# A macaron block on one core: the facts store moves to another queue, gathers go ahead of scatters, the last combine is split between engines

## The chip, the cores and the metric

One core of a Trainium2 chip runs the kernel. The metric is device time in microseconds (us). Of the kernel before, 3 runs gave a median of 585.57 us (585.29 to 586.35). The profile comes from one more execution, which took 586.56 us itself; its recorded span, from the first to the last instruction, is 584.8 us.

## The reference

x has 4 x 256 = 1,024 tokens of 256 floats. The block is a feed-forward, an attention, and the same feed-forward again, with the same weights:

```
x = x + 0.5 * ffn(layernorm(x))
x = x + attention(layernorm(x))          # 32 heads of 8, rotary, banded bias, offset softmax
x = x + 0.5 * ffn(layernorm(x))

ffn(x):   scores = softmax(x @ gate_w.T)                 # 64 experts
          w, i = top_k(scores, 6)                        # 6 choices a token
          each expert takes its first 32 tokens          # capacity 32
          y = silu(buf @ w_gate) * (buf @ w_up) @ w_down # per expert, 256 -> 176 -> 256
          out = sum over the 6 choices of y * w          # tokens past capacity add nothing
          out += silu(x @ sw_gate) * (x @ sw_up) @ sw_down   # shared part, 352 wide
```

All arithmetic is float32.

## The kernel before

The tokens lie in 8 tiles of 128. `feed_forward` (L298) is called twice, the first time with `first` true, and `attention` stands between. Each engine has its own instruction stream, written out by hand, with semaphores between them; SP, ACT and POOL can also issue transfers, each on a queue of its own.

**One feed-forward stage** runs in three parts. (1) Routing. TensorE makes the logits (L741) and pieces of the shared part (`shared_up`, L754); ScalarE writes the exponentials (L523) and the ranks (L529) into the tile `facts`; VectorE sorts out which token sits in which of the 64 x 32 expert slots and writes `gather_index` (L628). The normed tokens go to the table `token_rows` in HBM by 8 transfers of 128 KB (L392), and the 516 KB of facts follow by one transfer that ScalarE issues on its own queue (L533). (2) The expert loop over 16 chunks of 4 experts (128 slots). A gather (L480) brings a chunk's 128 rows of 1,540 bytes (0.197 MB) from `token_rows`; TensorE turns them (`rows_in`, L801), multiplies (`up`, L817), turns the hidden rows (`hidden`, L826 and L827) and multiplies again (`down`, L838 and L843); ScalarE applies silu (L550) and the weight of each slot (L557, the tile `y`); a scatter (L492) writes the 128 rows of y (0.131 MB) to `choice_table` in HBM, 6 rows a token. (3) The combine. 8 transfers of 768 KB (L439) bring the six choices of each tile back, and they are summed onto x.

**Order of the loop.** TensorE issues up(n), down(n-1), rows_in(n+1), hidden(n). After hidden(0) comes `shared_down(0)` (L763), after hidden(1), hidden(2) and hidden(3) one `shared_up` each, and after hidden(4) `shared_down(1)`. A shared_up is 8 matmuls of 512 columns, a shared_down 24 of 256. VectorE adds the first shared half to x (`shared_add`, L646) at the end of its turn 1, and makes the products `sh_hT` (L638) at the end of turns 2 to 4. POOL issues gathers 0 to 3, and then for each n scatter(n), which waits for y(n), and gather(n+4), which waits for rows_in(n) to have emptied its buffer.

**The weights** come in chunks of 2.16 MB (1,408 + 512 + 192 KB, three transfers each on SP's queue, L280 to L282) into a ring of 8 slots: load(n) for n of 8 and more waits for down(n-8). In the first stage SP issues load 0 and 1, the 8 stores of normed tokens, load 2, the zeros of `choice_table` (`zero_table`, L294, 8 transfers of 768 KB) and loads 3 to 7. Before the second stage, during attention, chunks 0 to 3 and the zeros have been loaded already; it begins with the 8 stores and loads 4 to 7.

**The combine before.** For each tile POOL adds choice 5 to choice 4 (L504) and x to that (L506), while VectorE adds choices 2 and 3 onto 0 and 1 in one instruction of 512 columns (L712), then 1 onto 0 (L715), and then POOL's part (L718). In the first stage the norm of the attention follows tile by tile on VectorE; in the last, SP stores each tile to the output (L444).

## Time and profile before

| what | value |
|---|---|
| median of 3 runs | 585.57 us |
| the profiled execution itself | 586.56 us |
| its span | 584.8 us |
| first stage | about 0 to 208 us |
| attention | about 208 to 408 us |
| second stage | 408.8 to 584.8 us |
| busy: TensorE, VectorE, ScalarE, POOL | 433.1, 313.5, 224.3, 131.3 us |
| moved by transfers | 117.05 MB, 200 GB/s in the mean |

Times of rows count from the span's start. PE is the TensorE matmul, PEld its weight load, DVE the VectorE, ACT the ScalarE, and a name with q behind it (SPq, ACTq) is the issuing sequencer of that engine. PEclk is the granted TensorE clock as a share of full speed: 1.00 is 2.4 GHz, 0.50 is 1.2 GHz. In a row of an instruction, the bracket says how long its engine had been idle and what ended the wait.

### The profile page before, as it was taken

Reading aid. Unit: us, or ns where it says so; the run is one execution under the profiler, and the core shown is the slowest. Engines: PE = TensorE matmul, PEld = TensorE weight load, DVE = VectorE, ACT = ScalarE, POOL = GpSimd, SP = SyncE. Lnnn points to the kernel's source line nnn. Section 1 sums busy time; section 2 is a strip of 40 time slices with the busy share of each in tenths; the row PEclk is TensorE's granted clock in tenths of the full one; section 3 lists DMA queues with packets and bytes.
Section 4 is the critical chain, followed back from the end, with each engine's and each line's share of the span. In section 5 each row is a group of like instructions: output and inputs, shape, how many; then the busy total and the mean of one; then the engine's idle time right before and its main releaser. Section 6 shows DMA issues by size and latency. Waiting matters only on the chain. (4 is left out here: it accounts for less than half of the span.)

```text
span 584.8 us, 10669 instructions
## 1 busy us (share of the span) xinstructions
PE 433.1 (74%) x3248; PEld 248.9 (43%) x3248; DVE 313.5 (54%) x1323; ACT 224.3 (38%) x607; POOL 131.3 (22%) x243
## 2 busy tenths in 40 slices
PE   2964887966807959999999999966953887976800
PEld 2722433522304536666666666644711532622300
DVE  5352213333449965888888888857441213232448
ACT  1320011111204556988888888855320011111200
POOL 1002112233454420111111111000002112233455
PEclk9986888987957975999999999999685878887955
DMA  8999999997472069980020000000893366697275
GB/s 253 333 363 388 329 352 356 354 346 271 146 319 121 0 240 357 361 284 1 0 72 2 0 0 1 0 2 0 291 362 102 135 207 199 241 370 262 74 296 216
DMA packets 39178, 117.05 MB, mean 200 GB/s; under 512 B 4482, under 2 KB 24036, under 8 KB 34532
## 3 DMA queue, kind: packets, MB, share of 16 engines
q1 hardware_dynamic: 33476, 105.02, 51.0%
q0 software_dynamic: 3584, 10.51, 5.4%
q10 hardware_dynamic: 2080, 1.06, 0.7%
q8 instruction: 19, 0.31, 0.2%
q14 instruction: 19, 0.16, 0.1%
HBM read 95.58 MB, written 20.98 MB: 199 GB/s over the span
## 5 line engine op out<-in xcount | busy, mean ns | idle before, releaser
L1178 PE MATMUL bank<-ident,at_probs 128*128 128x128 f32 x384 | 65.8, 292 | 7.1 <-ACT at_probsT L1032 4.2
L492 POOL DMA_INDIRECT choice_table<-ff_y,ff_scatter_index x32 | 32.4, 1012 | 155.1 <-ACT ff_y L557 155.1
L1043 ACT ACTIVATE at_probs<-scratch,at_neg_max 128x256 f32<-128x256 f32 x128 | 63.3, 494 | 0.0
L676 DVE TENSOR_TENSOR ff_h<-bank,ff_gsilu 128x176 f32<-128x176 f32 x32 | 10.9, 341 | 97.3 <-ACT ff_gsilu L550 97.3
L1167 PE MATMUL bank<-at_qkT 32*128 32x256 f32 (+1 forms) x512 | 61.3, 365 | 2.0 <-DVE at_neg_max L1108 2.0
L550 ACT ACTIVATE ff_gsilu<-bank 128x176 f32<-128x176 f32 x32 | 10.1, 317 | 134.3 <-PE bank L817 134.3
L1108 DVE CUSTOM_DVE_ANT_0 scratch<-bank,at_bias,at_neg_offset 128x256 f32<-128x256 f32 x128 | 61.4, 480 | 0.1
L1041 ACT ACTIVATE at_probs<-scratch,at_neg_max 128x128 f32<-128x128 f32 x128 | 50.4, 394 | 27.6 <-DVE at_neg_max L1108 24.8
L1178 PEld LDWEIGHTS bank<-ident,at_probs 128*128 128x128 f32 x384 | 41.4, 144 | 38.7 <-DVE at_probsT L1076 14.3
L1106 DVE CUSTOM_DVE_ANT_0 scratch<-bank,at_bias,at_neg_offset 128x128 f32<-128x128 f32 x128 | 44.7, 349 | 24.4 <-issue 19.2
L480 POOL DMA_INDIRECT ff_xg<-token_rows,ff_gather_index x32 | 33.1, 1034 | 104.3 <-DMA token_rows<-ff_facts 95.1
L653 DVE COPY ff_xgT<-bank 128x256 f32<-128x256 f32 x32 | 13.6, 424 | 68.5 <-PE bank L801 68.5
L754 PE MATMUL bank<-xnT,sh_gate 128*128 128x512 f32 (+1 forms) x48 | 36.9, 910 | 13.3 <-DVE ff_sh_hT L638 7.7
L801 PE MATMUL bank<-ident,ff_xg 128*128 128x128 f32 x64 | 15.8, 333 | 40.2 <-DMA ff_xg<-token_rows,ff_gather_index 40.2
L1167 PEld LDWEIGHTS bank<-at_qkT 32*128 32x128 f32 x512 | 34.8, 196 | 14.4 <-issue 12.0
L1076 DVE COPY at_probsT<-bank 128x384 f32<-128x384 f32 x64 | 35.5, 555 | 1.5 <-PE bank L1178 1.5
L958 POOL COPY xn<-at_heads_out 128x64 f32 (+1 forms) x32 | 7.6, 236 | 107.0 <-DVE at_heads_out L1089 107.0
L801 PEld LDWEIGHTS bank<-ident,ff_xg 128*128 128x128 f32 x64 | 7.0, 154 | 56.3 <-DMA ff_xg<-token_rows,ff_gather_index 43.8
L817 PE MATMUL bank<-w_wide,ff_xgT 128*32 128x352 f32 x256 | 29.0, 576 | 1.3 <-DVE ff_xgT L653 1.0
L540 ACT ACTIVATE ff_sh_silu<-bank 128x512 f32<-128x512 f32 (+1 forms) x12 | 6.9, 594 | 60.1 <-PE bank L754 60.1
L763 PE MATMUL bank<-sh_down,ff_sh_hT 128*128 128x256 f32 (+1 forms) x96 | 27.3, 452 | 3.5 <-DVE ff_sh_hT L638 3.5
L1032 ACT COPY at_probsT<-bank 128x384 f32<-128x384 f32 x64 | 29.3, 458 | 1.1 <-PE bank L1178 1.1
(164 smaller groups left out, 784.8 us busy)
## 6 DMA issues: line engine op xcount, KB each, us to landing
w_wide<-in_w_gu SPq DMA_DIRECT2D x16, 1408.0 KB, 11.3
choice_table<-zeros SPq DMA_DIRECT2D x16, 768.0 KB, 10.1
scratch<-in_w_gu SPq DMA_DIRECT2D x8, 1408.0 KB, 11.4
ff_w_wide<-in_w_gu SPq DMA_DIRECT2D x8, 1408.0 KB, 15.9
w_wide<-in_w_lo SPq DMA_DIRECT2D x16, 512.0 KB, 11.9
scratch<-choice_table SPq DMA_DIRECT2D x8, 768.0 KB, 6.5
ff_w_wide<-choice_table SPq DMA_DIRECT2D x8, 768.0 KB, 11.8
scratch<-in_w_lo SPq DMA_DIRECT2D x8, 512.0 KB, 12.3
```

What stands on the lines that cost most here:

```text
L480: pool.indirect_dma_start(out=xg[n % AHEAD][:, :], out_offset=None, in_=w.rows, in_offset=bass.IndirectOffsetOnAxis(ap=gather_index[:, n:n ...
L492: pool.indirect_dma_start(out=w.table, out_offset=bass.IndirectOffsetOnAxis(ap=scatter_index[:, n:n + 1], axis=0), in_=y[:, n % YBUFS, :], ...
L754: ins = pe.matmul(to[0:SH[part], :], weights[:, c, cols], m.xnT[:, c, half * 512:half * 512 + 512], start=(c == 0), stop=(c == KC - 1))
L817: ins = pe.matmul(gu_banks[par][rows, 0:2 * I], xgT[:, par, c * P + e * CAP:c * P + (e + 1) * CAP], wgu[:, e, c, :], start=(c == 0), stop= ...
L1032: act.copy(probsT[:, (2 * p + 1) % 8, :], probs_banks[1][:, 0:P + S]).then_inc(pT_act, 1)
L1041: act.activation(probs[:, k, 0:P], neg_scores[:, k % 4, 0:P], ACT.Exp, bias=neg_max[:, k, 0:1], scale=-1.0).then_inc(exp_done, 1)
L1043: act.activation(probs[:, k, P:P + S], neg_scores[:, k % 4, P:P + S], ACT.Exp, bias=neg_max[:, k, 1:2], scale=-1.0).then_inc(exp_done, 1)
L1076: vec.tensor_copy(probsT[:, 2 * p % 8, :], probs_banks[0][:, 0:P + S]).then_inc(pT_vec, 1)
L1106: vec.tensor_tensor_reduce(neg_scores[:, k % 4, 0:P], scores[:, 0:P], tiles[:, P:2 * P], -1.0, off, ALU.add, ALU.min, neg_max[:, k, 0:1]). ...
L1108: vec.tensor_tensor_reduce(neg_scores[:, k % 4, P:P + S], scores[:, P:P + S], tiles, -1.0, off, ALU.add, ALU.min, neg_max[:, k, 1:2]).then ...
L1167: ins = pe.matmul(score_banks[g][:, 0:P] if tile == 0 else score_banks[g][:, P:P + S], qkT[rows, q2, tile, 0, :], qkT[rows, q2, 0, 1, :] i ...
L1178: ins = pe.transpose(probs_banks[a][:, j * P:j * P + P], probs[:, (2 * p + a) % 8, j * P:j * P + P], m.ident[:, :])
```

## The change

- The facts transfer is issued by SP instead of ScalarE. In the first stage it stands behind load 2 and ahead of the zeros and loads 3 to 7; in the second behind loads 4 and 5 and ahead of loads 6 and 7. SP waits there for the facts.
- On POOL, in turn n, gather(n+4) comes first and then scatter(n-1).
- The second half of the shared part moves in the loop: the three shared_ups go behind hidden(5), hidden(7) and hidden(9), and shared_down(1) behind hidden(11). VectorE's first shared_add moves from turn 1 to turn 0, its second from turn 6 to turn 12; ScalarE's silus and VectorE's products go to turns 6, 8 and 10.
- POOL takes no part in the combine any more. In the first stage VectorE does all of it in four instructions a tile (768 columns, then three of 256). In the last, TensorE sums choices 2 to 5 into PSUM by four matmuls with the identity, and VectorE does three adds of 256 columns a tile.

```diff
@@ sync
             for t in range(NT):
                 store_xn(t)
+            early_loads = range(2, 3) if first else range(KEPT, KEPT + 2)
+            for n in early_loads:
+                load(n)
+            sp.wait_ge(rsum_ready, 1)
+            sp.wait_ge(rank_ready, 1)
+            sp.wait_ge(expl_ready, NT)
+            sp.dma_start(row_tiles[:, :, DM:ROW], facts[:, :, :]).then_inc(facts_stored, 16)
             if first:
-                load(2)
                 zero_table(sp, w, m, range(NT), table_zeroed)
-                for n in range(3, RING):
-                    load(n)
-            else:
-                for n in range(KEPT, RING):
-                    load(n)
+            for n in range(early_loads.stop, RING):
+                load(n)
@@ gpsimd
-            for n in range(AHEAD):
-                gather(n)
-            for n in range(NC):
+            def scatter(n):
                 pool.wait_ge(y_ready, n + 1)
                 pool.wait_ge(scatter_ready, n + 1)
...
+            for n in range(AHEAD):
+                gather(n)
+            for n in range(NC):
                 if n + AHEAD < NC:
                     gather(n + AHEAD)
-            pool.wait_ge(sh_added, 4)
-            for t in range(NT):
-                pool.wait_ge(choices_loaded[t], 16)
-                fifth, sixth = (choice_rows[t][:, k * DM:(k + 1) * DM] for k in (4, 5))
-                pool.tensor_tensor(fifth, fifth, sixth, ALU.add).then_inc(last_pair_ready, 1)
-                pool.wait_ge(last_pair_ready, t + 1)
-                pool.tensor_tensor(fifth, fifth, m.x[:, t, :], ALU.add).then_inc(last_x_ready, 1)
+                if n > 0:
+                    scatter(n - 1)
+            scatter(NC - 1)
@@ scalar
-            act.wait_ge(rsum_ready, 1)
-            act.wait_ge(rank_ready, 1)
-            act.wait_ge(expl_ready, NT)
-            act.dma_start(row_tiles[:, :, DM:ROW], facts[:, :, :]).then_inc(facts_stored, 16)
...
-                if 1 <= n <= 3:
-                    shared_silu(2 + n)
+                if n in (6, 8, 10):
+                    shared_silu(n // 2)
@@ vector
-                if n == 1:
+                if n == 0:
                     shared_add(0)
-                if 2 <= n <= 4:
-                    shared_hidden(1 + n)
-                if n == 6:
+                if n in (6, 8, 10):
+                    shared_hidden(n // 2)
+                if n == 12:
                     shared_add(1)
...
-                vec.tensor_tensor(rows[:, 0:2 * DM], rows[:, 0:2 * DM], rows[:, 2 * DM:4 * DM], ALU.add)\
+                if last:
+                    vec.tensor_tensor(rows[:, 0:DM], rows[:, 0:DM], rows[:, DM:2 * DM], ALU.add).then_inc(total_ready, 1)
+                    vec.wait_ge(total_ready, t + 1)
+                    vec.tensor_tensor(rows[:, 0:DM], rows[:, 0:DM], m.x[:, t, :], ALU.add).then_inc(third_ready, 1)
+                    vec.wait_ge(third_ready, t + 1)
+                    vec.wait_ge(four_psum, t + 1)
+                    vec.tensor_tensor(m.x[:, t, :], bank[t % 4][:, 0:DM], rows[:, 0:DM], ALU.add).then_inc(x_ready, 1)
+                    continue
+                vec.tensor_tensor(rows[:, 0:3 * DM], rows[:, 0:3 * DM], rows[:, 3 * DM:6 * DM], ALU.add)\
                    .then_inc(threes_ready, 1)
                 vec.wait_ge(threes_ready, t + 1)
+                vec.tensor_tensor(m.x[:, t, :], m.x[:, t, :], rows[:, 2 * DM:3 * DM], ALU.add).then_inc(third_ready, 1)
                 vec.tensor_tensor(rows[:, 0:DM], rows[:, 0:DM], rows[:, DM:2 * DM], ALU.add).then_inc(total_ready, 1)
+                vec.wait_ge(third_ready, t + 1)
                 vec.wait_ge(total_ready, t + 1)
-                vec.wait_ge(last_x_ready, t + 1)
-                vec.tensor_tensor(m.x[:, t, :], rows[:, 0:DM], rows[:, 4 * DM:5 * DM], ALU.add).then_inc(x_ready, 1)
+                vec.tensor_tensor(m.x[:, t, :], m.x[:, t, :], rows[:, 0:DM], ALU.add).then_inc(x_ready, 1)
@@ tensor
-                if 1 <= n <= 3:
-                    shared_up(2 + n)
-                if n == 4:
+                if n in (5, 7, 9):
+                    shared_up((n + 1) // 2)
+                if n == 11:
                     shared_down(1)
             down(NC - 1)
+            if last:
+                for t in range(NT):
+                    pe.wait_ge(choices_loaded[t], 16)
+                    if t >= 4:
+                        pe.wait_ge(x_ready, t - 3)
+                    for k in range(2, TOPK):
+                        ins = pe.matmul(bank[t % 4][:, 0:DM], m.ident[:, :], choice_rows[t][:, k * DM:(k + 1) * DM],
+                                        start=(k == 2), stop=(k == TOPK - 1))
+                    ins.then_inc(four_psum, 1)
```

## Rows read from the trace of the kernel before

**Rows 1.** Busy time by stretch; behind the engines PEclk, DMA share, GB/s.

```profile
0.00:32.00 32.00, 19.66 (x71) 14.67 (x72) 14.71 (x74) 7.89 (x23) 2.16 (x15) 1.00 0.95 301
32.00:142.00 110.00, 78.86 (x507) 37.19 (x509) 30.48 (x132) 13.55 (x29) 24.86 (x24) 0.82 1.03 354
408.80:427.00 18.20, 16.88 (x63) 11.66 (x63) 8.78 (x39) 6.10 (x21) 0.00 (x0) 0.72 0.88 294
...
444.50:558.50 114.00, 87.97 (x664) 40.44 (x664) 33.29 (x152) 14.43 (x35) 32.52 (x32) 0.83 0.57 199
558.50:584.80 26.30, 0.00 (x0) 0.00 (x0) 18.53 (x24) 0.00 (x0) 14.26 (x16) 0.50 0.73 279
```

**Rows 2.** Timeline around the facts, both stages: start us, us, engine, line.

```profile
23.01 23.96 SPq L294 DMA_DIRECT2D choice_table<-zeros  x8
...
33.64 0.40 ACTq L533 DMA_DIRECT2D token_rows<-ff_facts  x1
...
426.30 0.38 ACTq L533 DMA_DIRECT2D token_rows<-ff_facts  x1
...
429.62 0.17 DVE L628 TENSOR_SCALAR ff_gather_index<-bank 128x16 uint32<-128x16 f32 x1 [0.38 <-PE bank L789]
...
444.52 1.09 POOL L480 DMA_INDIRECT ff_xg<-token_rows,ff_gather_index  x1 [54.10 <-DMA token_rows<-ff_facts]
...
447.78 0.69 PE L801 MATMUL bank<-ident,ff_xg 128*128 128x128 f32 x2 [12.97 <-DMA ff_xg<-token_rows,ff_gather_index]
```

**Rows 3.** The chain of waits, second stage, the shared part: start us, us, what.

```profile
421.94 3.44 PE bank L754 x8
...
453.47 5.39 PE bank L763 x24
...
464.81 6.44 PE bank L754 x8
```

**Rows 4.** Waits of the second stage: us in total, times, longest.

```profile
PE bank L801 <- DMA ff_xg<-token_rows,ff_gather_index: 21.7, 3, 13.0
```

**Rows 5.** DMA issues of the page: KB where known, us to landing.

```profile
token_rows<-ff_facts ACTq DMA_DIRECT2D x2, 516.0 KB, 13.6
...
ff_xg<-token_rows,ff_gather_index POOLq DMA_INDIRECT x32, 7.5
choice_table<-ff_y,ff_scatter_index POOLq DMA_INDIRECT x32, 6.2
```

**Rows 6.** Timeline of the expert loops: the last y's, load 8, two turns of up.

```profile
159.41 0.47 ACT L557 ACTIVATE ff_y<-bank,ff_slot_weight 128x256 f32<-128x256 f32 x1 [2.05 <-PE bank L843]
...
461.26 0.33 SPq L280 DMA_DIRECT2D w_wide<-in_w_gu  x1
...
507.48 1.42 PE L817 MATMUL bank<-ff_w_wide,ff_xgT 128*32 128x352 f32 x16
...
510.77 1.42 PE L817 MATMUL bank<-ff_w_wide,ff_xgT 128*32 128x352 f32 x16
...
554.85 0.47 ACT L557 ACTIVATE ff_y<-bank,ff_slot_weight 128x256 f32<-128x256 f32 x1 [2.05 <-PE bank L843]
```

**Rows 7.** Timeline of the last combine, and four matmuls of 512 columns.

```profile
558.55 2.00 SPq L439 DMA_DIRECT2D scratch<-choice_table  x4
...
576.57 0.72 POOL L504 TENSOR_TENSOR ff_w_wide<-ff_w_wide 128x256 f32<-128x256 f32 x1 [0.26 <-DMA ff_w_wide<-choice_table]
...
582.24 0.42 DVE L718 TENSOR_TENSOR x<-ff_w_wide 128x256 f32<-128x256 f32 x1
...
180.31 3.56 PE L252 MATMUL bank<-scratch,xnT 128*128 128x512 f32 x4
```

**Rows 8.** Timeline of the first combine on VectorE: tile 0, tile 4, what follows.

```profile
167.45 0.69 DVE L712 TENSOR_TENSOR scratch<-scratch 128x512 f32<-128x512 f32 x1 [9.37 <-DMA scratch<-choice_table]
...
182.80 0.68 DVE L712 TENSOR_TENSOR ff_w_wide<-ff_w_wide 128x512 f32<-128x512 f32 x1
...
193.41 0.42 DVE L197 TENSOR_TENSOR w_wide<-w_wide,rope_sin 128x256 f32<-128x256 f32 x1
```

More of the change, by code:

```diff
@@ L357, in feed_forward @@
          sh_up_psum, sh_silu_ready, sh_hT_ready, sh_y_psum, sh_added, xgT_psum, xgT_ready, gu_psum, silu_ready,
-         h_ready, hT_psum, hT_ready, y_psum, y_ready, last_pair_ready, last_x_ready, threes_ready, total_ready,
+         h_ready, hT_psum, hT_ready, y_psum, y_ready, four_psum, threes_ready, third_ready, total_ready,
          x_ready, out_stored, qkv_psum, qkv_copied, sin_done, cos_done, qk_ready, pad_ready, staged) = [
@@ L365, in feed_forward @@
                  "sh_up_psum sh_silu_ready sh_hT_ready sh_y_psum sh_added xgT_psum xgT_ready gu_psum silu_ready "
-                 "h_ready hT_psum hT_ready y_psum y_ready last_pair_ready last_x_ready threes_ready total_ready "
+                 "h_ready hT_psum hT_ready y_psum y_ready four_psum threes_ready third_ready total_ready "
                  "x_ready out_stored qkv_psum qkv_copied sin_done cos_done qk_ready pad_ready staged").split()]
```

## The prediction

> **What bounds the kernel now.** I read first the busy time by stretch, because the two feed-forward stages share their code but not their limit. From 32 to 142 us the transfer engines are busy all the time at 354 GB/s; in the loop of the second stage their share is 0.57 at 199 GB/s, and TensorE, though busy 88 of 114 us, has a granted clock of 0.83 [rows 1]. So the first loop is bound by bytes and the second is not. Next the timeline around the facts. They are issued at 426.30 on ScalarE's queue, the first gather starts at 444.52, and TensorE begins the loop at 447.78 after 12.97 us of idling; the gather index had been there since 429.8 [rows 2]. Only the facts were late. Then the chain of waits: the same eight matmuls of a shared_up take 3.44 us in one place and 6.44 in another [rows 3], a factor of nearly two, which is that of the two clock levels, 2.4 and 1.2 GHz; the 6.44 follow a pause in which TensorE waited for VectorE. Last the waits: TensorE stood still three times for a gather, 21.7 us, of which the first is 13.0 [rows 4]. A gather takes 7.5 us to land [rows 5], while the turns of the loop come every 3.29 us when nothing is late (507.48 to 510.77) [rows 6].
>
> **Part 1, facts in the second stage.** On SP the facts stand behind the 8 stores (1.05 MB) and loads 4 and 5 (4.33 MB). That is 5.38 MB, and by 427.0 the transfers had moved 18.2 us x 294 GB/s = 5.35 MB [rows 1], so SP's queue is empty just when the facts are ready. Alone they should land in some 4 us: the upper end is 13.6, the median under load [rows 5], the lower 2.15, the last store of 128 KB (part 4), and an empty queue is nearer to the lower one. That is about 430.5, together with the index. SP pays one issue of 0.4 us, and loads 6 and 7, six issues, go out behind it some 10 us later than now; up(6) needs them more than 30 us on. These loads now share the engines with gather 0, so I give it 6.5 us instead of the 3.3 seen here (444.52 to 447.78 [rows 2]). The loop begins at 437.1 instead of 447.8: **gain 10.7** (8 to 13).
>
> **Part 2, the loop of the second stage.** Before, it took from 447.78 to the last y at 555.32, 107.5 us [rows 2, 6]. After, I follow TensorE from the loop's start t0. Up to hidden(1) nothing changes: 464.81 less the 2.78 us of waiting is t0 + 14.3. VectorE's first shared_add now runs beside up(1), so that wait is gone. Then up(15) comes 13 turns of 3.29, three shared_ups and one shared_down later; with TensorE never idle I take the full-clock prices 3.44 and 5.39 [rows 3]: 14.3 + 42.8 + 10.3 + 5.4 = t0 + 72.8. The other limit is bytes: load 8 goes out when down(0) is done (461.26 [rows 6], t0 + 13.5), and behind it come 8 loads of 2.16 MB, 10 gathers of 0.197 and 14 scatters of 0.131, 21.1 MB, at 354 GB/s 59.6 us, with 2 us of landing t0 + 75. So bytes and matmuls meet, and bytes win by two. From up(15) to the last y is 5.5 us at full clock in the trace: t0 + 80.5. **Gain 27.0**.
>
> That holds only if no gather is late. Gather(n+4) used to follow y(n), a turn and a half before rows_in(n+4) had no other work left; now it goes out when rows_in(n) and scatter(n-2) are through, one turn and about 4 us earlier. At 3.29 us a turn the lead grows from 5 to some 12 us, against landings of 7.5. The price on POOL is that scatter(n-1) stands behind gather(n+4) and its waits; a y buffer has four turns, 13 us, to be emptied, and a scatter lands in 6.2 [rows 5]. The moved products and silus (0.7 and 0.6 us a turn) lie beside 3.44 us of TensorE. Bounds: if the shared_ups stay at 6.44 and a few waits remain, 15; if the transfers run a tenth faster, 30.
>
> **Part 3, the first stage.** SP now stops behind load 2 until the facts are ready at 33.64 [rows 2]. What it has issued by then, 9.8 MB, is moved at about 32.5 (32 us x 301 GB/s = 9.6 MB [rows 1]). Behind the wait stand the zeros (8 transfers that took SP 24 us to issue [rows 2]) and loads 3 to 7, so the engines idle for some 3 us. Gathers start earlier, but chunks from 3 on wait for bytes. Until load 15 the old run moved another 110 us x 354 GB/s = 38.9 MB; the new one moves 1.1 MB more, since gathers and scatters are no longer left behind: 32 + 3 + 40.0/0.354 = 148. After that one turn is left, some 7 us at a mixed clock: last y at 155 instead of 159.9 [rows 6]. **Gain 4.9** (-3, if only the idling counts, to 10).
>
> **Part 4, the last combine.** The choices are issued at 558.55 and the last tile lands at about 576.5; VectorE ends at 582.66, the span at 584.8, so the store takes 2.15 [rows 1, 7]. POOL's removal takes away what delays VectorE, and transfers bound the rest: after the last landing come four matmuls, one add and the store. Four matmuls of 512 columns take 3.56 us [rows 7], so four of 256 take 1.8; the clock stands at 0.50 in this stretch [rows 1], and I keep it there. The add from PSUM is not in these rows; I take 0.42, that of 256 columns [rows 7], with twice that as its upper end. 576.5 + 0.1 + 1.8 + 0.5 + 2.15 = 581.1: **gain 3.6** (2 to 4.5). VectorE waits for TensorE with the next tile's adds behind it, but three adds (1.4 us) fit into the 2.25 us in which a tile lands (18.0/8).
>
> The Trainium skill (FP8 and Floating Point Precision, TensorE Precision Notes) says that true fp32 takes four passes through the array; by its figure, as an estimate, four matmuls of 256 columns at 1.2 GHz would be 3.4 us and not 1.8. The row decides for 1.8 here.
>
> **Part 5, the first combine.** VectorE's first four tiles took 15.35 us beside POOL, the next four 10.61 [rows 8], 2.65 a tile. New: 768 instead of 512 columns adds 0.27 (the step from 0.42 to 0.69 [rows 7, 8]), the add of x up to 0.4: 3.3 a tile, 26.4 against 25.96. **Loss 0.4** (0 to 1.1).
>
> Sum: 10.7 + 27.0 + 4.9 + 3.6 - 0.4 = 45.8. Against the profiled execution, 586.56 - 45.8 = 540.8; the median of the runs stands 1.0 lower: **540**.
>
> **The rivals.** (a) The gathers stay late: the other waits, 21.7 - 13.0 = 8.7 us [rows 4], remain and with them the half clock, 3 x 3.0 us. TensorE's path is then 78.3 + 17.7 = 96.0 us, part 2 brings 11.5, and the time is 555. For it speaks that SP's loads are queued deep all through the new loop; against it that the lead more than doubles. (b) The facts land no earlier to speak of, because on SP they stand behind two loads instead of none: part 1 shrinks to 3, 548. The match of 5.35 and 5.38 MB speaks against it. (c) Slower: gathers and scatters share one software queue, and under load it serves them one after the other, 7.5 + 6.2 = 13.7 us a chunk [rows 5]. Then 32 chunks take 438 us where I forecast loops of 111 and 80.5, and the time is about 787; it turns slower than before from 7.4 us a chunk on. The turns of 3.29 us [rows 6], each with one of both, speak against it. (d) The identity matmuls cost twice the row, 3.56 us a tile: TensorE falls 7 x 1.3 us behind the landings and needs 1.8 more, 551. The page named above would have it so; the row speaks against it.
>
> **How the numbers follow.** Forecast 0.63, (a) 0.19, (b) 0.11, (d) 0.03, (c) 0.02, and 0.02 that gains and losses cancel or worse. All ends of the terms on the good side give 585.6 - 57 = 528; the bad ends together 565, and with (a) inside, 558 leaves out less than 2 in 10. Faster by over 0.2% (1.2 us, about what a measurement can tell here) 0.96, within 0.2% 0.01, slower 0.03, which is (c) and half of that last case.
>
> **What would show it.** The first gather of the second stage near 431 and rows_in(0) near 437; L801 waiting for gathers once, not three times; the last three shared_ups near 3.5 us each; the last y of the first stage near 155; the last x 2.4 us after the last choices land. It is wrong if L801 still waits inside the loop, if the turns behind hidden(5) run at half clock, or if up waits for weights for more than a few us.

## The result, and the profile after

The changed kernel takes 551.12 us (median of 4 executions, 544.95 to 561.48) where the kernel before took 585.43 us beside it: a ratio of 0.9401, 95% interval 0.9322 to 0.9481. It is faster, by about 34 us, where 45 had been forecast. The ratios here and below leave out executions that lie over 1.5% above the fastest of their kernel (save for after_again, where too few would be left). The profiled execution took 544.95 us, its span is 543.2, which is 41.6 less than before; that execution lies 6 us below the median, and that difference needs an explanation of its own (experiments 6 and 8).

Where the 41.6 us of span come from, by marks that both traces have:

| stretch | before | after | gain | forecast |
|---|---|---|---|---|
| span's start to the issue of the first choices | 163.1 | 158.5 | 4.6 | 4.9 |
| first combine and attention, to the start of the second stage | 245.7 | 244.7 | 1.0 | -0.4 |
| second stage to the first rows_in | 38.96 | 33.89 | 5.1 | 10.7 |
| loop, first rows_in to the end of the last y | 107.54 | 78.78 | 28.8 | 27.0 |
| last y to the issue of the choices | 3.23 | 3.22 | 0 | 0 |
| issue of the choices to the end | 26.24 | 24.08 | 2.2 | 3.6 |

The second stage starts at 403.25 (first store of rows) instead of 408.8. First the busy time by stretch, as in [rows 1]: the first stage up to 32 us, its loop, the second loop, the last combine. Behind the engines stand PEclk, DMA share and GB/s.

```profile
0.00:32.00 32.00, 18.97 (x79) 12.81 (x79) 16.69 (x77) 9.25 (x25) 2.17 (x15) 0.89 0.93 302
32.00:142.00 110.00, 81.65 (x596) 37.85 (x595) 33.93 (x154) 14.26 (x34) 29.59 (x29) 0.84 1.03 352
437.10:516.00 78.90, 75.44 (x664) 36.16 (x664) 33.25 (x152) 14.12 (x35) 27.33 (x27) 0.97 0.81 288
519.10:543.20 24.10, 15.98 (x64) 13.18 (x64) 9.54 (x24) 0.00 (x0) 0.00 (x0) 0.84 0.81 306
```

The first loop is what it was, bound by bytes. The second has the same 664 matmul records in 78.9 us instead of 114, at a granted clock of 0.97 instead of 0.83, and moves 288 GB/s instead of 199. So TensorE is nearly always busy, and the transfers are not far from their limit either. Two marks of this loop, load 8 and the last y, from the timelines of SP and ScalarE:

```profile
450.25 0.33 SPq L280 DMA_DIRECT2D w_wide<-in_w_gu  x1
...
515.45 0.47 ACT L552 ACTIVATE ff_y<-bank,ff_slot_weight 128x256 f32<-128x256 f32 x1 [2.05 <-PE bank L847]
```

The timeline around the facts, second stage (start us, us, engine, line), to be laid beside [rows 2]:

```profile
420.73 0.38 SPq L425 DMA_DIRECT2D token_rows<-ff_facts  x1
421.15 0.58 SPq L280 DMA_DIRECT2D ff_w_wide<-in_w_gu  x1
...
424.06 0.17 DVE L623 TENSOR_SCALAR ff_gather_index<-bank 128x16 uint32<-128x16 f32 x1 [0.37 <-PE bank L793]
...
428.35 1.08 POOL L483 DMA_INDIRECT ff_xg<-token_rows,ff_gather_index  x1 [43.49 <-DMA token_rows<-ff_facts]
...
437.14 0.69 PE L805 MATMUL bank<-ident,ff_xg 128*128 128x128 f32 x2 [7.85 <-DMA ff_xg<-token_rows,ff_gather_index]
```

The facts now land 6.7 us behind their issue, not some 17, but still 3 us behind the index; and TensorE then waits 7.85 us for the first gather, which starts at 428.35 and lands 8.75 us later. Loads 6 and 7 go out right behind the facts, from 421.15 on.

The chain of waits of the second loop, its shared part (start us, us, what), against [rows 3], and below it TensorE's waits of the second stage (us in total, times, longest), against [rows 4]:

```profile
428.35 8.75 DMA ff_xg<-token_rows,ff_gather_index
...
442.46 5.39 PE bank L767 x24
...
464.21 3.63 PE bank L758 x8
...
474.30 3.63 PE bank L758 x8
...
484.40 3.60 PE bank L758 x8
```

```profile
PE bank L805 <- DMA ff_xg<-token_rows,ff_gather_index: 7.9, 1, 7.9
PE bank L793 <- DVE ff_lists L617: 2.0, 1, 2.0
PE bank L821 <- DVE ff_xgT L648: 1.4, 2, 0.8
```

Three shared_ups of 3.6 us, none at 6.4, and one wait for a gather instead of three. Last the end of the kernel, from the timeline of TensorE, VectorE and SP, against [rows 7]:

```profile
519.14 2.05 SPq L442 DMA_DIRECT2D scratch<-choice_table  x4
...
523.43 8.80 PE L872 MATMUL bank<-scratch,ident 128*128 128x256 f32 x32 [8.05 <-DMA scratch<-choice_table]
...
532.08 5.34 PE L872 MATMUL bank<-ff_w_wide,ident 128*128 128x256 f32 x24
...
537.69 1.99 PE L872 MATMUL bank<-ff_w_wide,ident 128*128 128x256 f32 x8 [0.27 <-DMA ff_w_wide<-choice_table]
...
539.79 0.42 DVE L713 TENSOR_TENSOR x<-bank,ff_w_wide 128x256 f32<-128x256 f32 x1 [1.05 <-PE bank L872]
```

The last tile lands at about 537.6, 18.5 us behind the issue; matmuls and add take 2.5 us, the store 3.0. Note the counts: 8 tiles x 4 matmuls are 32, and the rows count 64. Each fp32 matmul stands as two records, and the transposes (L805, two a chunk, x2) as one each. So the 8 and 24 matmuls given above for a shared_up and a shared_down are records too: the code issues 4 and 12.

### The profile page after: what moved, and what is told of

It is laid out like the page before. It is cut to its first block and busy times, and to the rows that moved or that the text cites. A ratio compares the mean times of both kernels' runs of the same rounds, so it can differ in the third digit from the quotient of the medians.

```text
span 543.2 us, 10775 instructions
## 1 busy us (share of the span) xinstructions
PE 433.1 (80%) x3312; PEld 253.6 (47%) x3312; DVE 304.6 (56%) x1331; ACT 224.3 (41%) x607; POOL 102.7 (19%) x211
## 5 line engine op out<-in xcount | busy, mean ns | idle before, releaser
L671 DVE TENSOR_TENSOR ff_h<-bank,ff_gsilu 128x176 f32<-128x176 f32 x32 | 10.9, 341 | 78.3 <-ACT ff_gsilu L545 78.3
L493 POOL DMA_INDIRECT choice_table<-ff_y,ff_scatter_index x32 | 32.2, 1005 | 112.7 <-ACT ff_y L552 108.2
L821 PE MATMUL bank<-w_wide,ff_xgT 128*32 128x352 f32 x256 | 27.4, 547 | 9.7 <-issue 7.5
L758 PE MATMUL bank<-xnT,sh_gate 128*128 128x512 f32 (+1 forms) x48 | 29.4, 745 | 0.0
L1204 PE MATMUL bank<-at_probsT,at_v_quad 128*32 128x128 f32 (+1 forms) x512 | 27.8, 335 | 0.8 <-DVE at_heads_out L1102 0.8
L552 ACT ACTIVATE ff_y<-bank,ff_slot_weight 128x256 f32<-128x256 f32 x32 | 15.2, 474 | 27.6 <-PE bank L847 27.6
L1166 PE MATMUL bank<-ident,scratch 128*128 128x128 f32 x128 | 21.2, 292 | 6.7 <-PEq L306 6.1
L805 PE MATMUL bank<-ident,ff_xg 128*128 128x128 f32 x64 | 15.4, 326 | 13.1 <-DMA ff_xg<-token_rows,ff_gather_index 13.1
## 6 DMA issues: line engine op xcount, KB each, us to landing
scratch<-in_w_lo SPq DMA_DIRECT2D x8, 512.0 KB, 22.1
```

The lines of the kernel that those rows point to most:

```text
L493: pool.indirect_dma_start(out=w.table, out_offset=bass.IndirectOffsetOnAxis(ap=scatter_index[:, n:n + 1], axis=0), in_=y[:, n % YBUFS, :], ...
L758: ins = pe.matmul(to[0:SH[part], :], weights[:, c, cols], m.xnT[:, c, half * 512:half * 512 + 512], start=(c == 0), stop=(c == KC - 1))
L821: ins = pe.matmul(gu_banks[par][rows, 0:2 * I], xgT[:, par, c * P + e * CAP:c * P + (e + 1) * CAP], wgu[:, e, c, :], start=(c == 0), stop= ...
```

## The experiments

Each kernel is after.py with the edit shown. Its profiled execution gives the marks of this table, in us; "start" is from the first store of rows to the first rows_in, "loop" from there to the last y's end, "end" from the issue of the last choices to the span's end. Medians are of 6 executions, save after (4) and after_third (1); ratios go against the kernel before on the same chip. after_again and the three undo kernels ran on one chip, after_third, hold_loads, the two tails and mix_ahead_again on a second, early_gate_up, mix and mix_ahead on a third, so a ratio stands beside each median.

| kernel | y15, first stage | start | loop | end | span | median | ratio to before |
|---|---|---|---|---|---|---|---|
| before | 159.9 | 38.96 | 107.54 | 26.24 | 584.8 | | |
| after | 155.3 | 33.89 | 78.78 | 24.08 | 543.2 | 551.12 | 0.9401 (0.9322 to 0.9481) |
| after_again | 154.7 | 34.17 | 79.12 | 23.15 | 542.4 | 551.64 | 0.9439 (0.9384 to 0.9493) |
| after_third | 156.1 | 33.69 | 83.37 | 24.03 | 548.5 | 550.33 | |
| undo_facts | 153.2 | 40.55 | 79.56 | 23.97 | 551.4 | 554.63 | 0.9477 (0.9422 to 0.9533) |
| undo_order | 154.6 | 34.28 | 87.42 | 25.21 | 552.8 | 554.22 | 0.9504 (0.9444 to 0.9564) |
| undo_shared | 153.6 | 34.19 | 98.94 | 23.19 | 563.5 | 566.32 | 0.9682 (0.9619 to 0.9746) |
| hold_loads | 157.1 | 27.38 | 85.83 | 24.98 | 547.3 | 547.25 | 0.9338 (0.9266 to 0.9410) |
| tail_vector | 156.1 | 34.42 | 83.06 | 23.99 | 549.4 | 554.42 | 0.9487 (0.9408 to 0.9566) |
| tail_pool | 154.6 | 34.56 | 82.99 | 26.24 | 548.9 | 551.29 | 0.9445 (0.9380 to 0.9509) |
| early_gate_up | 154.7 | 35.09 | 80.49 | 22.98 | 544.7 | 548.77 | 0.9344 (0.9294 to 0.9394) |
| mix | 153.4 | 28.57 | 84.65 | 23.03 | 541.5 | 545.52 | 0.9308 (0.9254 to 0.9361) |
| mix_ahead | 152.4 | 31.9 | 77.90 | 23.07 | 537.3 | 545.27 | 0.9311 (0.9262 to 0.9360) |
| mix_ahead_again | 157.2 | 31.7 | 77.93 | 25.01 | 542.7 | 548.45 | 0.9411 (0.9366 to 0.9456) |

(For the two mix_ahead rows "start" counts from the first load, which there stands ahead of the stores.)

**1. after_again**, the same kernel beside the next three.

> The changed kernel once more, as the partner of the three runs beside it. Two questions. Its four earlier executions lay at 545, 551, 551 and 561 us, those of the kernel before at 581 to 586. Theory A: the spread comes from TensorE's clock, so an execution near 551 shows stretches of the loops or of the last combine at half clock that the profile at 545 does not show, with the same bytes per us. Theory B: it comes from the transfers, so the clock is the same and a stretch bound by bytes is longer. Expected: 545 to 552.

Measured: 551.64 us, with single executions at 544.1, 547.9, 549.7, 553.6, 553.9 and 554.0. The marks of its profile are those of after within 0.7 us in every stretch but the end (23.15 against 24.08). The profile is of the execution at 544.1, so it leaves the question of the spread open.

**2. undo_facts**: the facts back on ScalarE's queue, SP's loads as before.

```diff
-            sp.dma_start(row_tiles[:, :, DM:ROW], facts[:, :, :]).then_inc(facts_stored, 16)
+            act.dma_start(row_tiles[:, :, DM:ROW], facts[:, :, :]).then_inc(facts_stored, 16)
```

(The three waits go with it, and SP issues its loads without a stop.)

> The facts go back to ScalarE's queue, all else as in the changed kernel. Theory A (the facts store is worth what the trace shows): in the second stage the loop begins 5 us later after the stage's start (38.9 instead of 33.8), the first stage is bound by bytes and stays within 3 us, so 5 us slower than the changed kernel, about 555. Rival: the early facts are worth nothing, because the loop waits for weights later on anyway: same time within 2 us.

The second stage starts its loop 6.4 to 6.7 us later, and the chain of waits of undo_facts shows the whole of it in one piece:

```profile
421.54 18.93 DMA token_rows<-ff_facts
...
441.38 3.17 DMA ff_xg<-token_rows,ff_gather_index
```

18.93 us for the facts, because loads 4 to 7 were ahead of them in the transfer engines; but the gather then landed in 3.17, since those loads were over by then (the last landed at 439.83, the facts at 440.47; the DMA share falls to 0.04 in 438-443). In the changed kernel 6.70 + 8.75 = 15.45 us stand for these 22.1. So the facts' queue is worth the 6.65 us between these sums in this stage, and part of what it saves is paid again by the gather. In the first stage SP then holds the zeros and loads 3 to 7 back; whether that costs anything is not shown. The last y comes at 153.2 here and at 154.7 to 156.1 in the three profiles of the changed kernel, but over all profiles at 152.4 to 157.2 with the facts of this stage on ScalarE (four) and at 153.6 to 157.1 with them on SP (nine). By the medians undo_facts is 3.0 us slower than after_again, where 5 were expected, and the intervals of the two overlap.

**3. undo_order**: on POOL scatter(n) ahead of gather(n+4) again.

```diff
+                scatter(n)
                 if n + AHEAD < NC:
                     gather(n + AHEAD)
-                if n > 0:
-                    scatter(n - 1)
-            scatter(NC - 1)
```

> Scatter(n) ahead of gather(n+4) again, all else as in the changed kernel. Theory A (the gathers' lead matters): in the second loop gathers come late again, two to four waits of 3 to 5 us of TensorE inside the loop, which also lower the clock: second loop 88 to 95 us instead of 79, so 10 to 15 us slower. Rival (the moved shared part alone did it, since it spreads the turns): no more than 3 us slower. First stage: bound by bytes, within 3 us.

The loop takes 87.42 us, 8.3 more than in after_again; of TensorE's waits one group has grown, and it is the late gather, six times instead of once:

```profile
PE bank L803 <- DMA ff_xg<-token_rows,ff_gather_index: 14.7, 6, 7.7
```

The longest of them, 7.7 us, is that of the first gather, which stands ahead of the loop; the other five make 7.0. By the medians the kernel is only 2.6 us slower than after_again (554.22 against 551.64), not 10 to 15, and the intervals overlap, so the times alone do not rule out the rival. Against the loop of after_third (experiment 6) the order is worth 4.0 us and not 8.3: there TensorE waited for the last weights, which here landed 5.9 us before the last up began (513.01 and 518.88).

**4. undo_shared**: second half of the shared part back in turns 1 to 4.

```diff
-                if n in (5, 7, 9):
-                    shared_up((n + 1) // 2)
-                if n == 11:
+                if 1 <= n <= 3:
+                    shared_up(2 + n)
+                if n == 4:
                     shared_down(1)
```

(ScalarE's silus and VectorE's products and adds go back with it.)

> The shared part goes back to turns 1 to 4, with the new order of gathers and the facts on SP. Theory A (the place of the shared part matters): the three shared_ups wait for VectorE and run at half clock, and loads 9 to 12 are asked for some 10 us apart instead of 3.3, so that the last loads come late: second loop 92 to 97 us instead of 79, some 16 us slower. Rival (the order of the gathers alone did it): no more than 3 us slower. First stage: bound by bytes, within 3 us.

The loop takes 98.94 us, 19.8 more than in after_again, and by the medians the kernel is 14.7 us slower, near the 16 expected, and the two intervals do not overlap. TensorE's waits for VectorE and its half clock are both back, and the last weights come late, as the timeline of TensorE shows:

```profile
457.70 2.37 PE L758 MATMUL bank<-xnT,sh_gate 128*128 128x512 f32 x4 [2.78 <-DVE x L641]
...
467.99 1.98 PE L758 MATMUL bank<-xnT,sh_gate 128*128 128x512 f32 x4 [1.75 <-DVE ff_sh_hT L633]
...
476.95 1.96 PE L758 MATMUL bank<-xnT,sh_gate 128*96 128x512 f32 x4 [2.10 <-DVE ff_sh_hT L633]
...
485.54 7.14 PE L767 MATMUL bank<-sh_down,ff_sh_hT 128*128 128x256 f32 x24 [1.75 <-DVE ff_sh_hT L633]
...
528.31 2.60 PE L821 MATMUL bank<-ff_w_wide,ff_xgT 128*32 128x352 f32 x16 [2.79 <-issue]
```

Four waits for VectorE of 1.75 to 2.78 us (8.4 together), one shared_down of 7.14 us instead of 5.39, a wait of 2.79 us for the weights of the last up, which then runs at half clock (2.60 instead of 1.41), and a granted clock of 0.86 over the loop instead of 0.97. From before to after the loop fell by 28.8; in these profiles the two undone parts give 8.3 and 19.8, 28.1 together. That they add up is so against the two fastest executions of the changed kernel alone: against the loop of after_third they are 4.0 and 15.6 of 24.2. Either way the place of the shared part is the largest single gain of the change.

**5. tail_vector and tail_pool**: the last combine without the identity matmuls, on VectorE alone (four instructions a tile, as in the first combine), or with POOL as before.

```diff
-                if last:
-                    vec.tensor_tensor(rows[:, 0:DM], rows[:, 0:DM], rows[:, DM:2 * DM], ALU.add).then_inc(total_ready, 1)
...
-                    continue
...
-                    for k in range(2, TOPK):
-                        ins = pe.matmul(bank[t % 4][:, 0:DM], m.ident[:, :], choice_rows[t][:, k * DM:(k + 1) * DM],
...
```

```diff
+                    pool.tensor_tensor(fifth, fifth, sixth, ALU.add).then_inc(third_ready, 1)
+                    pool.wait_ge(third_ready, 2 * t + 1)
+                    pool.tensor_tensor(fifth, fifth, m.x[:, t, :], ALU.add).then_inc(third_ready, 1)
...
```

(The first diff is of tail_vector, the second of tail_pool; without the branch for `last` VectorE does in the last combine what it does in the first.)

> The last combine without TensorE: VectorE does it in the four adds of the first combine (768 columns, then three of 256), without the norm. Theory A (the identity matmuls bring little, because transfers bound this stretch): 2.25 us a tile from the first landing on, the tail 24 to 25.5 us instead of 23.2 to 24.1, so 0.5 to 2 us slower. Theory B (the spread of the executions, 544 to 554 us, comes from TensorE's clock in the last combine): then these executions lie closer together than those of the changed kernel, within 5 us. Rival: VectorE alone falls far behind the landings, 4 us slower or more.

> The last combine as in the kernel before (POOL adds choices 4 and 5 and x, VectorE the rest), all else as in the changed kernel. Theory A: the tail is that of the kernel before, 26.2 us instead of 23.2 to 24.1, 2 to 3 us slower than the changed kernel. Rival (the transfers end this stretch whatever the adders do): within 1 us.

From the issue of the choices to the end: 24.08, 23.15 and 24.03 us with the matmuls, 23.99 on VectorE alone, 26.24 with POOL, which is the time of the kernel before. From the last landing on, the profiles without POOL take 4.7 to 5.8 us, tail_pool and the kernel before 8.3. So in the profiles the gain of this part is POOL's leaving, some 2 us, and the matmuls add nothing that shows. The times are too coarse for either: tail_pool's median (551.29) is that of the changed kernel, tail_vector's (554.42) lies 2.8 above it, and the intervals overlap. The rows tell why POOL costs: in the timeline of tail_pool VectorE's add of 256 columns takes 0.83 us while POOL works and 0.42 when it has ended.

```profile
539.90 0.83 DVE L719 TENSOR_TENSOR ff_w_wide<-ff_w_wide 128x256 f32<-128x256 f32 x1
540.73 0.72 POOL L511 TENSOR_TENSOR ff_w_wide<-ff_w_wide 128x256 f32<-128x256 f32 x1 [0.29 <-DMA ff_w_wide<-choice_table]
540.76 0.97 DVE L723 TENSOR_TENSOR x<-ff_w_wide 128x256 f32<-128x256 f32 x1
...
545.94 0.42 DVE L719 TENSOR_TENSOR ff_w_wide<-ff_w_wide 128x256 f32<-128x256 f32 x1
```

The executions of tail_vector lie between 548 and 561 us, no closer together than those of the changed kernel, so TensorE's clock in the last combine does not make their spread.

**6. after_third**, the same kernel beside hold_loads and the two tails.

> The changed kernel a third time, for its profile alone. If it falls near 551 us, the stretches show which of them is longer than in the profile at 545: attention (244.7 us from the choices' issue to the second stage there), the second loop (79), or the last combine (24). Theory A: the last combine, by TensorE at half clock, up to 8 us. Theory B: attention, 2 to 3 us, and the loop, by gathers that come late.

This profile is of an execution at 550.3, the median's size. Against the profile at 545 it has the same start, the same end and the same attention (244.8 us), 0.8 us more in the first stage, and 4.6 more in the second loop. The timeline of TensorE shows where, first after_third, then the profile of after at the same place:

```profile
510.06 0.42 PE L831 MATMUL bank<-ident,ff_h 128*48 128x128 f32 x2
513.38 1.68 PE L821 MATMUL bank<-ff_w_wide,ff_xgT 128*32 128x352 f32 x16 [2.90 <-issue]
514.71 1.21 PE L842 MATMUL bank<-ff_w_wide,ff_hT 128*32 128x256 f32 x8
515.85 1.07 PE L847 MATMUL bank<-ff_w_hi,ff_hT 48*32 48x256 f32 x8
```

```profile
509.19 0.42 PE L831 MATMUL bank<-ident,ff_h 128*48 128x128 f32 x2
510.45 1.41 PE L821 MATMUL bank<-ff_w_wide,ff_xgT 128*32 128x352 f32 x16 [0.84 <-DVE ff_xgT L648]
511.63 0.67 PE L842 MATMUL bank<-ff_w_wide,ff_hT 128*32 128x256 f32 x8
512.23 0.64 PE L847 MATMUL bank<-ff_w_hi,ff_hT 48*32 48x256 f32 x8
```

Before the last up TensorE stands still for 2.90 us, and what it waits for is the last part of load 15. The DMA issues of the two traces (KB, us to landing; first after_third, issued at 486.07, then after, issued at 484.17) put its landing at 513.3 and 510.4:

```profile
ff_w_hi<-in_w_hi SPq DMA_DIRECT2D x1, 192.0 KB, 27.2
```

```profile
ff_w_hi<-in_w_hi SPq DMA_DIRECT2D x1, 192.0 KB, 26.2
```

The last up begins 0.09 us behind that landing in both, so the 0.84 us in after end with the weights too, although the row names VectorE. In after_third TensorE then goes on at a granted clock of 0.73 and 0.50, and the last matmuls take 1.1 to 1.2 us instead of 0.65. The longer wait costs about 2, and the lower clock as much again. The profiles of tail_vector and tail_pool, whose second stage is the same up to the last combine, show it too: a wait of 2.9 and of 2.4 us before the last up, and loops of 83.06 and 82.99 us; in after_again the wait is 1.2 us, and the clock stays at 1.00. So theory B had the place, the loop, but not what is late there: not a gather, the weights. Why the last weights land 73.2 and 73.6 us behind the loop's start in two profiles and 74.8 to 76.0 in three is open.

**7. hold_loads**: in the second stage, loads 6 and 7 wait until the first gather's rows are turned.

```diff
+            if last:
+                sp.wait_ge(xgT_psum, 1)
             for n in range(early_loads.stop, RING):
                 load(n)
```

> In the second stage SP holds loads 6 and 7 back until the first gathered rows have been turned (one wait more on SP). Theory A (the facts and gather 0 are slow because loads 6 and 7, issued right behind the facts, share the transfer engines with them): facts land in some 4 us instead of 6.7, gather 0 in 3 to 4 instead of 8.8, so the loop begins 27 to 30 us after the stage's start instead of 33.9 and stays at 79 us: 4 to 7 us faster than the changed kernel. Rival (the bytes are missing later): the loop begins as early but grows by the same amount, because up(6) to up(15) wait for weights: same time within 2 us.

The start is 6.5 us shorter (27.38 instead of 33.89), as the chain of waits shows:

```profile
423.40 5.75 DMA token_rows<-ff_facts
...
430.06 3.19 DMA ff_xg<-token_rows,ff_gather_index
```

The gather is back to 3.19 us; the facts gain only 1 us (5.75 against 6.70), so they need nearly 6 us even with no load behind them. What was ahead of them is in these 6: the last part of load 5 landed at 427.54, 4.1 us behind the facts' issue and 1.6 before they landed. But the loop is 7 us longer than in after and 2.5 longer than in after_third, since the two loads now move behind its start: TensorE waits twice for weights near the end, and runs at half clock behind the second wait.

```profile
PE bank L823 <- issue: 6.0, 2, 3.1
```

What the start gains, the end of the loop gives back in this profile; by the median 4.4 us remain against after_again (547.25 and 551.64, on two chips), with intervals that overlap. The median thus has the size of theory A, the profile the mechanism of the rival.

**8. early_gate_up, mix and mix_ahead.** In early_gate_up the gate-and-up part of a load (1,408 of 2,112 KB) goes out as soon as up(n-8) has read the old one. In mix, loads 6 and 7 are held as in hold_loads too, and the facts of the first stage are on ScalarE's queue again. In mix_ahead moreover loads 4 to 6 stand ahead of the stores of the rows, and only load 7 is held.

```diff
-            for n in range(RING, NC):
-                sp.wait_ge(y_psum, n + 1 - RING)
-                load(n)
+            for n in range(RING, NC + 1):
+                if n < NC:
+                    sp.wait_ge(gu_psum, n + 1 - RING)
+                    load_gate_up(sp, w, slots[n % RING], weights_loaded[n % RING], n)
+                if n > RING:
+                    sp.wait_ge(y_psum, n - RING)
+                    load_down(sp, w, slots[(n - 1) % RING], weights_loaded[(n - 1) % RING], n - 1)
```

> As after, but SP issues the gate-and-up part of chunk n (1,408 of a load's 2,112 KB) when chunk n-8 has read it, and only the other two parts when chunk n-8 is done. What is to be settled: the executions of after lie between 544 and 561 us, and in the runs so far the second loop took 78.8 and 79.1 us in two profiles and 83.0 to 83.4 us in three, where the last weights came up to 3 us late (TensorE idle 2.9 us before L821) and the last two chunks then ran at a granted clock of .50. Theory A (weights late at the end of the loop make the upper half of the spread): in the second stage the transfers stand nearly still for 12 us behind the loop's start (DMA share .15 in 443-448), because load 8 waits for chunk 0 to be finished; 1.4 MB issued some 8 us earlier is 4 us of transfers at 360 GB/s, more than the 3 us that are missing. So no pause above 1 us before L821 after chunk 10, granted clock 1.00 up to the last chunk, second loop 78.3-79.2 us, first loop the same as after (its transfers never stand still), span of the profile 542-544 and median of the executions 544-547 instead of 551. Theory B (the spread is the chip's own, or comes from the gathers): the second loop is again 83 us in some executions and the median stays at 550-552.

> Three edits on after: gate-and-up parts issued early as in early_gate_up; loads 6 and 7 of the second stage held until the first gather's rows are turned, as in hold_loads; and the facts of the first stage on ACT's queue as in before, of the second on SP's. Theory A (the three terms add up): first stage y15 at 153-154 instead of 155-156 (gain 2); start of the second loop 27.4 us behind the stage's start instead of 33.9 (gain 6.5); second loop 79 us if the early parts make up for the 4.2 MB that now move after the loop's start, so span 533-537, median 535-538. Theory B (the bytes take the start's gain back): the 12 us of transfers held back are not made up, TensorE waits for weights at the end of the loop, loop 83-86 us, the stage ends where it did in hold_loads, span and median 540-546.

> As mix, but in the second stage loads 4, 5 and 6 are issued ahead of the stores of the rows, in the 5 us in which the transfers stood half idle (share .55 in 403-408), and only load 7 is held. Theory A (bytes decide the loop, the start can stand the move): the rows are stored by 21-22 us behind the stage's start, the facts by 24-25, the loop starts at +27.4 to +29 and ends 78.3-79 us later, one chunk's load (6 us) less to move after its start than in mix; span 533-537, and ahead of mix by 3 us or more if mix's loop is bound by bytes. Theory B: the rows and the facts come behind 6.3 MB of weights and are late, first gather at +28 or later, loop start +31 to +34, and the gain is lost at the start: span 540-544.

> The same kernel as mix_ahead, once more, because its profiled execution (539.0 us) was 6 us below the median of its other runs and no profile shows a slower one. Theory A (the weights are still late in the slower ones): if this profile is of a slower execution, TensorE waits for weights (L844 <- issue) near the end of the second loop and the loop is 82 us or longer instead of 77.9. Theory B (something ahead of the second stage varies): the loop is again 78-79 us, and the difference stands in the loop of the first stage, which was 101.9 in that profile against 107.8 in mix, or in the attention. Median 543-547, 0.925-0.936 of before.

In early_gate_up the late weights are gone: no wait for them in the second loop, a granted clock of 1.00 from 448 to 519, and the last part of load 15 landed at 510.28, 2.7 us before the last up (513.01), where after had 0.09. That bears out the cause, with one reservation: the profile is of the fastest of its six executions, and the fastest of the changed kernel did not lose much to weights either. The loop is 80.49 all the same, not 78.3 to 79.2, because this time the clock was low at its beginning (0.51 in 443-448). Its executions lie between 546 and 557, the median is 548.8, above the 544 to 547 expected: late weights do not account for the whole spread.

In mix the start's 5 to 6 us are gained, and the bytes take as much back, as its second theory said: 2.65 us of waiting for weights before an up at 504.86, and at the loop's beginning shared_down(0) at half clock, 7.49 us in the timeline of TensorE instead of 5.39:

```profile
436.27 7.49 PE L786 MATMUL bank<-sh_down,ff_sh_hT 128*128 128x256 f32 x24
...
504.86 2.29 PE L840 MATMUL bank<-ff_w_wide,ff_xgT 128*32 128x352 f32 x16 [2.65 <-issue]
```

Span (541.5) and median (545.5) lie where the second theory put them. In mix_ahead the loop is 77.90 and 77.93 us, the shortest of all, and the start is 31.9 and 31.7, since the facts behind more loads take 9.7 us. Together that is 109.8 and 109.7 us for the part that took 112.7 in after: the loop as its first theory had it, the start as its second. The best execution of all is its first (538.99), but by the medians it is no faster than mix (545.27 against 545.52), where 3 us were expected. Its second run, though, has a ratio of 0.9411, above the 0.925 to 0.936 expected, which is that of the changed kernel, so that mix_ahead beats the changed kernel is likely by its stages and not shown by its times. The second run was to tell whether the weights are still late in slower executions: in its profile they are not, and the loop is the same, but that profile is of the fastest of its six executions, so the slower ones stay unseen; the 5 us between the two profiles stand in the first stage's loop (106.8 against 101.9) and in the last combine (25.0 against 23.1), where the last choices landed 20.3 us behind their issue instead of 18.4. Why these vary stays open.

## Why the prediction came out as it did

The forecast was 540, with a range of 528 to 558; the median is 551.1. The sign and the order of size held, and so did the mechanism of the largest term. Term by term:

**Part 2, the loop** (27.0 forecast, 28.8 measured), is right: 28.8 in the profile, 24.2 in that of after_third. The two experiments that undo its halves show the reasons given: with the gathers behind the scatters TensorE waits for five of them inside the loop, and with the shared part in its old place it waits for VectorE and loses its clock. They show one more: late weights in undo_shared. Load 8 went out 13.1 us behind the loop's start, 13.5 forecast. "Bytes and matmuls meet, and bytes win by two" was right as well: in all five profiles of this loop (after, after_again, after_third and the two tails) the last up began 0.09 us behind the landing of the last weights, 73.2 to 76.0 us behind the loop's start where 75 had been forecast. What the step left out is the price behind the wait. From the last up on it took 5.5 us at full clock, and that held where TensorE had waited 0.84 us (loop 78.8); behind 2.90 us the clock fell and the same work took 7.9 (loop 83.4). The step from the profiled execution to the median failed: 1.0 us was taken off, and it was 6.2 the other way. 4.6 of these stand in the second loop of the one profile taken near the median.

**Part 1, the facts** (10.7 forecast, 5.1 measured), has the right mechanism and the wrong size, and it is the largest miss in the sum by parts. "Alone they should land in some 4 us" failed: they took 6.70, and 5.75 even where no load was sent behind them. Part of the reason is that "SP's queue is empty just when the facts are ready" was not so. The busy time by stretch of the changed kernel (last number GB/s) shows that the transfers start slowly:

```profile
403.00:408.00 5.00, 4.70 (x25) 4.73 (x25) 0.07 (x1) 0.00 (x0) 0.00 (x0) 0.59 0.55 182
408.00:413.00 5.00, 5.00 (x13) 3.07 (x13) 2.48 (x23) 3.02 (x9) 0.00 (x0) 0.50 0.90 282
413.00:418.00 5.00, 5.00 (x18) 2.62 (x17) 3.08 (x9) 2.20 (x11) 0.00 (x0) 0.89 1.01 324
418.00:423.00 5.00, 2.46 (x13) 1.13 (x11) 4.25 (x15) 2.89 (x4) 0.00 (x0) 1.00 0.99 345
```

0.91 + 1.41 + 1.62 MB and 2.73 us at 345 GB/s make 4.88 MB by 420.73, so some 0.5 of the 5.38 MB, 1.5 us, were still ahead of the facts. The mean of 294 GB/s over 18.2 us hid that, and the facts came after 17.5. The other 5 us are not taken apart by any run: the last part of load 5 landed only at 424.84, 4.1 us behind the facts' issue, and the facts 2.6 us later. Nearness to a store of 128 KB was no guide either way. "I give it 6.5 us" for gather 0 failed as well: it took 8.75 beside loads 6 and 7, 3.19 without them. With the 2.7 and 2.3 us that these are too low, the forecast would have been 5.7; the rest is some 0.9 us between the facts' landing and the gather's start, which both traces have (427.43 to 428.35 here, 443.61 to 444.52 before) and the sum left out. Rival (b), the two loads ahead of the facts, was thus true in part: 1.5 us by the bytes, at most 4.1 by the landings.

**Part 3, the first stage** (4.9 forecast, 4.6 measured), is right in its number: last y at 155.30 for 155. Its mechanism is not shown. None of the undone parts brings the last y back to 159.9: it comes at 153.2, 154.6 and 153.6 in undo_facts, undo_order and undo_shared. Over all kernels after the change it varies from 152.4 to 157.2, as much as the term itself, so luck may have a part in it, and the price of the wait on SP stays open.

**Part 4, the last combine** (3.6 forecast, by its own terms 3.7; 2.2 measured). The step "four matmuls of 512 columns take 3.56 us" misread the row: by the two records of an fp32 matmul the x4 of [rows 7] are two matmuls, so four of 256 columns take 3.56 us at that clock. The price of 1.8 came out all the same, because the clock did not stay at 0.50. That is luck, since nothing in the step foresaw it: the first tile's four matmuls took 3.7 us (523.43 to 527.1) at a granted clock of 0.54, those of tiles 1 to 6 then 1.73 a tile at full clock, the last 1.99. So the passage of the Trainium skill set against it (FP8 and Floating Point Precision, TensorE Precision Notes) was right and my reading of the row wrong: four passes of 256 columns at 2.4 GHz are 0.43 us a matmul by its figure, an estimate, and 1.73 / 4 = 0.43 is measured. Rival (d)'s price is real, but only at the lower clock, where one tile of eight met it. By tail_vector the gain would have been the same without the matmuls. What kept it at 2.2 is the transfers: last landing 18.5 us behind the issue against the 18.0 assumed, and a store of 3.0 instead of 2.15. The second is the profiled execution's: in eight other profiles with the matmuls the end comes 4.7 us behind the last landing, where 4.55 had been forecast, in after 5.6.

**Part 5, the first combine** (loss 0.4), measured 26.32 us from the first add (162.81) to the first rotation (189.13) against 25.96: a loss of 0.36. The attention behind it is about 1.4 us shorter, which no step foresaw; with the first combine it varies between 244 and 248 us in kernels that touch neither.

**The signs.** Rows_in(0) came 33.9 us behind the stage's start and not 28; the waits for gathers fell from three to one, the shared_ups to 3.6 and the last x came 2.5 us behind the last landing, as said. Of the signs of being wrong one came near: up waited for weights for 2.4 to 2.9 us in three profiles of this loop. Rival (a) fell with the one wait, rival (c) with a loop of 78.8 us for 16 gathers and 16 scatters.

## What to carry to other kernels

Where two limits come out within a few per cent of each other, forecast both sides and what the loser costs: here the longer wait at the loop's end cost 2 us and the lower clock behind it as much again (after_third), and the gain of an earlier start was given back by bytes that had to move later. Before a row with a count sets a price, count the instructions in the code and see how many records each one leaves. A transfer that is on the path should be priced with what is sent right behind it, since that delays the next one: the first gather took 8.75 us instead of 3.19. And a kernel whose executions spread by 10 us needs more than one profile, or a part looks larger or smaller by what the profiled execution happened to be: the order of the gathers was worth 8.3 us against one profile and 4.0 against another.

## What the runs showed of the hardware

An fp32 matmul leaves two records, a transpose one (64 records of L872 for 32 matmuls, two of L805 for two transposes). VectorE's add of 256 fp32 columns takes 0.42 us alone and 0.83 beside POOL's adds (tail_pool). A gather of 128 rows lands in 3.2 us with the transfers idle (hold_loads) and in 8.75 with two loads of weights in flight (after). And behind a wait of 2.90 us at the loop's end (after_third) TensorE's granted clock fell to 0.50 for the rest of the loop, while behind the waits of 0.84 us in after and 1.2 us in after_again it stayed at 1.00; in hold_loads it stayed up behind a wait of 3.08 us (504.13) and fell behind the next, of 2.97 us (510.34), and in mix it was back at full with the next chunk.
